# Kept router probabilities in two scalar-tensor-tensor operations instead of three operations

### Which function is being tuned?

```python
# per batch: autocorrelation attention, residual, layernorm, then
base_out = einsum('btd,od->bto', x, base_W) + base_b
logits = einsum('btd,nd->btn', x, router_W) + router_b      # 15 logits per token
probs = softmax(logits, axis=-1)
topk_p, topk_i = top_k(probs, 8)                            # the 8 largest are kept
onehot = (expert_map[topk_i][..., None] == arange(8))
w = einsum('btk,btke->bte', topk_p, onehot)                 # one weight per expert
h = einsum('btd,erd->bter', x, A)                           # 8 experts x 16
lora = einsum('bter,eor->bto', h * w[..., None], B) * 2.0
x = x + tanh(g_ffn[0]) * (base_out + lora)
# then the second layer: attention over the context, and a clamped low-rank layer
```

### Which lines change?

The kept probabilities are exp(logit) times a mask of the eight largest logits, times the inverse of the sum. Before, one operation made mask x inverse, a second multiplied by exp, and a third multiplied by the one-hot map of experts. Now one scalar-tensor-tensor operation makes mask x exp from two tensors, and a second makes one-hot x inverse x kept, with the inverse sum as its column operand. The counter of the chain of steps goes from 8 to 7.

```diff
-            chy, cht, chr_ = Chain(dve, dve_y, 2), Chain(dve, dve_t, 7), Chain(dve, dve_r, 8)
+            chy, cht, chr_ = Chain(dve, dve_y, 2), Chain(dve, dve_t, 7), Chain(dve, dve_r, 7)
...
-            def keep_probs():
-                chr_.wait()
-                chr_.add(nc.vector.tensor_scalar(pm[:, :], lg2[:, :], NEG_TEST, pinv[:, 0:1], ALU.is_lt, ALU.mult))
-
             def kept_probs():
                 chr_.wait()
-                chr_.add(nc.vector.tensor_tensor(pm[:, :], pm[:, :], pe_[:, :], ALU.mult))
+                chr_.add(nc.vector.scalar_tensor_tensor(pm[:, :], lg2[:, :], NEG_TEST, pe_[:, :],
+                                                        ALU.is_lt, ALU.mult))
 
             def probs_of_experts():
                 chr_.wait()
-                chr_.add(nc.vector.tensor_tensor(poh[:, :, :], onehot[:, :, :],
-                                                 pm[:, :].unsqueeze(1).to_broadcast([P, E, NR]), ALU.mult))
+                chr_.add(nc.vector.scalar_tensor_tensor(poh[:, :, :], onehot[:, :, :], pinv[:, 0:1],
+                                                        pm[:, :].unsqueeze(1).to_broadcast([P, E, NR]),
+                                                        ALU.mult, ALU.mult))
...
                     inverse_exp_sum(b - 1)
-                    keep_probs()
                     kept_probs()
```

### What did one profiled run look like?

How to read it: one execution, slowest core, us unless ns; L and a number is a source line. 1 busy time by engine, 2 the same in 40 slices (tenths; PEclk the granted TensorE clock), 3 DMA queues, 4 the chain that set the end, 5 groups by cost and what they waited for, 6 DMA issues and landing times.

```text
span 1366.5 us, 23345 instructions
## 1 busy us (share of the span) xinstructions
PE 1258.2 (92%) x7360; PEld 1085.6 (79%) x7360; DVE 999.2 (73%) x2243; ACT 727.6 (53%) x1449; POOL 598.9 (44%) x583
## 2 busy tenths in 40 slices
PE   3589999999999999657999999999999999999976
PEld 2467777777777776546899989999999999999975
DVE  3788888888888886267776677667866776677642
ACT  5755555555555532056656555655555555555521
POOL 2555555555555543144453345334533453345310
PEclk9799999999999999888999999999999999999997
DMA  6322232333222220132111011101111111111000
GB/s 236 109 70 86 88 97 87 100 108 107 91 85 85 85 54 31 64 139 93 47 47 47 31 61 46 46 31 61 48 44 33 59 56 36 39 54 62 1 16 31
DMA packets 42683, 92.64 MB, mean 68 GB/s; under 512 B 4752, under 2 KB 22288, under 8 KB 42640
## 3 DMA queue, kind: packets, MB, share of 16 engines
q1 hardware_dynamic: 42640, 92.11, 21.0%
HBM read 62.67 MB, written 16.78 MB: 58 GB/s over the span
## 4 chain that ended last, share of the span: by engine, by line
PE 40%; DVE 10%; issue 4%; ACT 2%; POOL 0%; DVEq 0%; DMA 0%; POOLq 0%; ACTq 0%
PE ps_t L1544 6%; PE ps_f L83 6%; PE ps_f L85 6%; PE ps_f L84 6%; PE ps_o L83 3%; PE ps_o L85 3%; PE ps_o L84 3%; DVE neg_row_max L1365 3%; PE ps_s L83 3%; PE ps_s L84 3%; PE ps_s L85 2%; DVE probs_t_lo L1379 2%; DVE bn L1331 1%; DVE x L1387 1%; DVE y_t_lo L1392 1%
## 5 line engine op out<-in xcount | busy, mean ns | idle before, releaser
L1138 POOL TENSOR_SCALAR probs<-probs,row_inv,tanh_gates 128x1024 f32<-128x1024 f32 x128 | 153.7, 1201 | 228.8 <-DVE row_inv L1372 223.9
L1226 ACT ACTIVATE probs_t_hi<-ps_t 128x512 fp32r<-128x512 f32 x256 | 138.8, 595 | 119.0 <-PE ps_t L1544 118.9
L1365 DVE TENSOR_REDUCE neg_row_max<-ps_s 128x1 f32<-128x1024 f32 x128 | 155.5, 1215 | 61.3 <-PE ps_s L85 61.1
L1217 ACT ACTIVATE probs<-ps_s,neg_row_max 128x1024 f32<-128x1024 f32 x128 | 143.4, 1120 | 58.3 <-DVE neg_row_max L1365 58.3
L1379 DVE TENSOR_TENSOR probs_t_lo<-ps_t,probs_t_hi 128x512 fp32r<-128x512 f32 x256 | 163.8, 681 | 9.7 <-ACT probs_t_hi L1226 9.5
L83 PE MATMUL ps_o<-probs_t_hi,v_t_lo 128*128 128x256 f32 x512 | 152.8, 298 | 3.7 <-DVE x L1387 3.7
L1544 PE MATMUL ps_t<-ident,probs 128*128 128x128 f32 x1024 | 138.7, 277 | 15.0 <-DVE probs_t_lo L1379 8.3
L1544 PEld LDWEIGHTS ps_t<-ident,probs 128*128 128x128 f32 x1024 | 117.3, 141 | 43.9 <-POOL probs L1138 16.6
L85 PE MATMUL ps_o<-probs_t_hi,v_t_hi 128*128 128x256 f32 x512 | 145.6, 284 | 0.0
L84 PE MATMUL ps_o<-probs_t_lo,v_t_hi 128*128 128x256 f32 x512 | 145.5, 284 | 0.0
L83 PE MATMUL ps_f<-a_w_hi,y_t_lo 128*128 128x384 f32 x384 | 134.7, 351 | 3.8 <-ACT ps_f L1260 1.7
(11 more groups left out here) (208 smaller groups left out, 3230.4 us busy)
## 6 DMA issues: line engine op xcount, KB each, us to landing
x_ln<-in_x SPq DMA_DIRECT2D x16, 512.0 KB, 3.4
ctx<-in_ctx SPq DMA_DIRECT2D x16, 512.0 KB, 4.1
x_res<-in_x SPq DMA_DIRECT2D x16, 512.0 KB, 4.0
x_dram<-x SPq DMA_DIRECT2D x16, 512.0 KB, 2.9
x2in<-x_dram SPq DMA_DIRECT2D x16, 512.0 KB, 3.2
ctx_stage<-in_ctx SPq DMA_DIRECT2D x16, 512.0 KB, 4.1
ctx_stage<-in_ctx_t SPq DMA_DIRECT2D x16, 512.0 KB, 3.8
out<-z SPq DMA_DIRECT2D x16, 512.0 KB, 2.7
```

The source lines that it names most:

```text
L1138: nc.gpsimd.tensor_scalar(pr[n % 2][:, :], pr[n % 2][:, :], rinv[:, n:n + 1], tg[:, 0:1], ALU.mult, ALU.mult).then_inc(prob_r, 1)
L1217: nc.scalar.activation(pr[n % 2][:, :], ps_s[n % 2][:, :], ACT.Exp, bias=nmx[:, n:n + 1], accum_out=rsum[:, n:n + 1]).then_inc(exp_r, 1)
L1226: nc.scalar.activation(pth[g % 2][:, 4 * h:4 * h + 4, (n % GT) * P:(n % GT + 1) * P], ps_t[h][:, :].rearrange("p (k t) -> p k t", t=P), AC ...
L1365: nc.vector.tensor_reduce(nmx[:, n:n + 1], ps_s[n % 2][:, :], AX.X, ALU.max, negate=True).then_inc(max_r, 1)
```

### How long did it take before?

| what | value |
|---|---|
| median of 3 runs | 1366.94 us (1366.92 to 1368.96) |
| profiled execution, own time | 1368.35 us |
| its span in the trace | 1366.5 us |
| busy over the span: PE, DVE, ACT, POOL | 92%, 73%, 53%, 44% |
| 120 to 510 us (390 us of the first half): PE, DVE, ACT, POOL busy | 383.89, 346.05, 214.23, 208.27 us |
| granted TensorE clock, 120 to 510 us | 1.00 |

### What was expected?

TensorE was taken to bound the first half's steady periods, its only listed wait being for `h_w`. Closing it, 0.65 us x 14, takes 9 us off 1366.9 us: 1358 us, range 1354 to 1363.

### What happened to the run time?

Faster: a run takes 0.69% less time than it did.

The changed kernel takes 1361.2 us (median of 5 runs, 1357.12 to 1361.47) where the kernel before takes 1368.35 us in 5 runs beside it. The ratio is 0.9931 with a 95% interval of 0.9915 to 0.9948: faster by 0.52 to 0.85%, 7 to 12 us. (The quotient of the two medians, 0.9948, is not that ratio but the upper end of its interval.)

A forecast was written before the change was run, and what follows sets the result against it.

The forecast's parts named there:

- the operations were held rather than working: Router steps on VectorE ahead of `h_w`: three operations take 0.70, 1.22 and 2.43 us because GpSimd holds them.
- TensorE is the bound and its wait for `h_w` the whole price: First half: TensorE busy 383.89 of 390 us; only its `h_w` wait, 0.51 us a period, closes; the rest becomes VectorE slack.
- 2.2 us sooner: Router chain, if new operations are held: the two end with `z_im` instead of `q_lo`, `h_w` about 2.2 us sooner.
- the two new operations might be held or not, with the same time either way: Router chain: `h_w` some 3.8 us sooner if never held, about 2.2 us if held; both far exceed TensorE's wait.
- never held: Router's new operations run unheld: 4.35 us become about 0.5 us, `h_w` some 3.8 us sooner.
- The sum, 0.65 us x 14 = 9 us: Steady first-half periods: between 0.51 and 0.93 us gained in each of about 14, 7 to 13 us, taken as 9 us.
- The last periods give nothing: Last periods of the first half: little for TensorE to wait on, so no gain there.

### Why was the prediction right, and where it was not?

The forecast was 1358 us, range 1354 to 1363 us, worked out as 9 us off the 1366.9 us of the kernel before; measured were 1361.2 us, beside 1368.35 us for the kernel before. The main cause of the gain: VectorE's last product of the router (one-hot map times kept probabilities) no longer runs beside GpSimd's `q_lo`, a subtraction of 128x1024, so TensorE no longer waits for `h_w`, and the period of the first half falls from 31.90 to 30.97 us. Moving `q_lo` to a later place of GpSimd's list alone, with the three old operations in place, gave the same 30.97 us and 1360.25 us; making the first new operation twice put the last product back beside `q_lo` and the period back to 31.90 us, the time to 1369.14 us.

**That the operations were held rather than working: right.** The last old product took 2.43 us beside `q_lo` and 0.28 us when `q_lo` was moved away. The kernel before shows the same by itself in its last batches, where GpSimd does nothing beside the product, as here in batch 13:

```profile
508.57 0.28 DVE L694 TENSOR_TENSOR p_onehot<-onehot,p_kept 128x120 f32<-128x120 f32 x1
```

The Trainium skill's page "SBUF — State Buffer", section "Who interferes with whom", says that a VectorE instruction with two SBUF inputs and a GpSimd instruction that reads SBUF shut each other out, the second one for the whole of the first. The trace agrees for the products, which read two SBUF tensors as GpSimd's operations here do: in the steady periods each held one ended 0.03 to 0.15 us behind one of them. The operation that was removed, a mask times a column, reads only one such tensor and was held too (0.70 us in the period shown, 0.23 us in batch 13); why is not told apart here.

**That TensorE is the bound and its wait for `h_w` the whole price: right in the main.** In the changed kernel TensorE is busy 390.00 of 390 us. Adding four reductions, 13.0 us of VectorE work in that stretch, left TensorE's period at 30.97 us and took 1362.21 us. So the 2.7 us by which `h_w` follows the inverse sum sooner (2.21 us from one start to the other, 4.95 us before) is worth 0.93 us a period; the rest is VectorE idle, waiting for TensorE. For operations that are held, 2.2 us sooner had been forecast. The wait is not quite the whole price: 0.74 us of the 0.93 us were gained at its place, and the rest at matmuls behind it.

**That the two new operations might be held or not, with the same time either way: right in its outcome, with weak evidence.** They are held: one with `z_re`, one with `z_im`. The row that spoke for "never held", sixteen scalar-tensor-tensor operations of 1283 to 1286 ns in the second half, was no evidence: none of the sixteen overlaps any GpSimd operation. The first of them, at 716.03 us of the kernel before, and its two neighbours on GpSimd in the timeline:

```profile
716.03 1.28 DVE L1435 SCALAR_TENSOR_TENSOR z<-m,gamma,z 128x1024 f32<-128x1024 f32 x1
...
713.87 1.21 POOL L1138 TENSOR_SCALAR probs<-probs,row_inv,tanh_gates 128x1024 f32<-128x1024 f32 x1
717.89 1.20 POOL L1138 TENSOR_SCALAR probs<-probs,row_inv,tanh_gates 128x1024 f32<-128x1024 f32 x1 [2.81 <-DVE row_inv L1372]
```

GpSimd was idle from 715.08 to 717.89 us. Had the sum hung on this branch, it would have been wrong.

**The sum, 0.65 us x 14 = 9 us: mis-sized in both factors, which offset one another in part.** The sum took the gain of a period between the matmul's listed wait for `h_w`, 0.51 us, and the weight load's, 0.93 us, in about 14 periods. A period gives 0.93 us. That this equals the upper bound is in part chance: at the place of the wait, from the last matmul ahead of `h_w` to the first one behind it, 1.07 us became 0.33 us, 0.74 us less, and the other 0.19 us come in small steps at later matmuls, from a cause that stays open. The matmul's listed wait is smaller than 0.74 us because a matmul's end in the trace (0.39 us after its start) lies beyond the point where the next one could have started (0.23 us after it). The weight load's is larger because, with `h_w` there in time, its weights are loaded 0.23 us ahead of their matmul, and before, the two started together. The number of periods was too high: TensorE gained 11.0 us between batch 0 and batch 13, about 12 periods' worth. So a gain near 9 us was forecast by two errors in opposite directions. The period was also called 22 us, where it is 31.9 us; the number of waits, 12, came from the row, so the gain of a period did not hang on it.

**The last periods give nothing: right.** In the last three batches of the kernel before the router's operations are not held (0.23, 0.17 and 0.28 us in batch 13) and TensorE has no listed wait for `h_w`; it gains 0.25 us from batch 12 to batch 13, after 0.92 us or more in each of the eleven periods before. That only 7.2 us of the 11.0 us are left at the end of the profiled pair goes with the changed kernel's lower clock there (0.962 against 0.970 over the span). At equal clock more is left: at 0.969 one execution of the changed kernel lies 9.7 to 12.6 us below four of the kernel before, and at 0.964 the kernel with only `q_lo` moved lies 9.6 to 11.1 us below it. Why an execution is granted more or less clock there was not tried.

### What carries over to other kernels?

A small operation that takes many times its shortest duration, and ends when an operation of GpSimd does, is not worth shortening: ask how many such operations stand in the chain and which GpSimd operation each one meets, since moving that one can give the same gain (here 1360.25 us for moving one subtraction, 1361.2 us for rewriting three products). The price is read where the bounding engine waits for the end of the chain, from the spacing of its starts (1.07 us against 0.33 us here) rather than from listed idle time: the matmul's, 0.51 us, was too small for the 0.74 us lost there, and the weight load's, 0.93 us, too large. How much arrives is read at that engine too, not at the operation that now runs ahead of it. Before a constant duration is taken as proof that an operation is never held, see whether the other engine was running at all.

### What did the runs show of the hardware that was not expected?

A held operation on VectorE gets in between two operations of GpSimd that follow one another without a pause: in the steady periods each held operation here ended 0.03 to 0.15 us behind one GpSimd operation, while the next one, if it followed at once, already showed as running, and that next one took only little longer (`q_lo` 2.48 us in the changed kernel with the product ending 0.20 us into it, 2.41 us where no product was beside it, and 2.40 us in the kernel before, where the product waited beside it to its end). So in such a chain each operation costs one GpSimd operation, and one more or fewer decides which of them is met last: with the first new operation made twice (0.17 us of work), the product after it took 2.43 us instead of 1.33 us.

The sum per expert, a reduction with one SBUF input, took 0.277 to 0.279 us in all sixteen batches of the changed kernel, in twelve of them beside `q_lo`. The Trainium skill's page "SBUF — State Buffer", section "Who interferes with whom", says that such reductions never contend with GpSimd on trn2. The trace agrees.
